# A graph transformer layer: edges begun at attention unit 14, batch norm moved into the last head, layer norm piped into the convolution

## The chip, the cores and the metric

One core of one Trainium2 chip. The metric is the device time of one execution in microseconds (us). Three executions of the kernel before stand beside each other; one more was profiled.

## The reference, cut to what matters

1250 nodes with 512 features, 20000 edges sorted by target. All arithmetic is fp32.

```python
xn = layernorm(x)
x  = x + gat(xn, edges) + mix(xn)          # called x1 in the kernel
x  = x + ffn(layernorm(x))

gat:  h = xn @ W                            # 4 heads of 128
      softmax over the edges of each target, out = sum of weights * h[src], + bias
      (out - mean over nodes) / sqrt(var over nodes + eps) * gamma + beta      # batch norm
mix:  8 heads of 64: q = relu(..), k = relu(..); softmax(q k' / (sum(k) + eps)) v, then @ Wo.T + bo
ffn:  router convolution (3 taps), shared convolution (9 taps), 2 of 10 experts, layer norm
```

## The kernel before, in words

The program has four blocks, one after the other, with a barrier of all engines between them.

Block 1 makes the first layer norm, the features `h` (in `feature_table` in memory), and the sorted place of each edge record (`row_i`).

Block 2 is the long one. Ahead of its loop stand the projections of q, k and v (lines 1082 to 1108). Its loop runs over `TICKS`, in this text called units: unit number `tick` of `MH * NU` = 8 heads x 30. For each unit PE computes one tile of scores two units ahead of its use (`score`, L1030 and L1031), one product with v (`product`, L1043) and, for the next head, one matmul that serves the row maximum (`maximum_logits`, L1006). ACT takes the exponentials (L918), DVE the maxima (L761, L763). In the last head there is no next head, so it has no maxima. A unit has 512 columns in the first 20 of a head's 30 and 256 in the last 10.

Edges are worked in 52 batches of 4 chunks of 128 edges (`NG`, `NB`). Batch g belongs to unit `TICK_OF[g]`, spread evenly from `FIRST_TICK` = 34 to `LAST_TICK` = 228; its steps come at fixed lags behind that (`AT_SPREAD` = 1 up to `AT_PUT` = 11). Every engine runs the same loop over units and holds its own order of work by it, written out by hand; an engine that waits holds back all that stands behind it in its own list.

The edge records reach their order through memory: GpSimd (POOL) sends `CH` = 167 columns of records to `rec_table`, one indirect DMA each (L704), SP waits for all of them and loads them back into `rec_all` at unit `FIRST_TICK - 4` (L676 to L678), POOL turns one column into indices (L707) and then gathers the features of each batch with four indirect DMAs (L717), in a ring of four batches. DVE waits for `rec_all` in the first `spread_logits` (L887) and, inside it, for the gathered features (L793). PE waits for the maximum of one unit before it makes the next (`s_max`, L1003).

After the last unit the last pair of heads is divided by its sums: ACT copies them, SP moves them to memory and back (L627, L636), DVE inverts (`invert`, L773), SP stores and spreads the inverse (L640, L647), DVE multiplies (`normalise`, L778). In the loop this stands at units `end + 5` and `end + 11` to `end + 13`, with `end` = 240 for the last pair.

Block 3 (lines 1137 to 1276) is the batch norm, the output projection and the sum x1. SP loads x again and `wo_t`; POOL gathers the ten tiles of edge sums (L1199) and adds the shifts to x (L1201); PE does 40 matmuls of the projection (L1214), 10 that sum nodes (L1219) and 10 that sum squares (L1223); DVE divides, adds and then waits; POOL scales the ten node tiles (L1205) while DVE adds them to x and takes their statistics (L1257 to L1263).

Block 4 is the feed forward part. Its start: SP loads convolution weights (L1445) and constants; DVE clears `rc_act` and both halves of `yn_t` whole (L1754, L1757); then ten tiles go through DVE `yn` (L1770), PE transposes (L1564), ACT copy (L1699), DVE low half (L1766), while POOL adds `ln_b` to x1 (L1516). DVE then makes the low half of the weights (`split_conv`, L1751), and only after all ten tiles does PE begin the convolution (L1556): 10 portions of 3 taps, each over three spans of columns.

```python
        FIRST_TICK, LAST_TICK = 34, 228
        TICK_OF = [FIRST_TICK + g * (LAST_TICK - FIRST_TICK) // (NG - 1) for g in range(NG)]
...
                        if tick == FIRST_TICK - 4:
                            sp.wait_ge(s_sent, 16 * CH)
                            sp.dma_start(rec_all[:], rec_table.rearrange("(p c) j -> p c j", p=P)).then_inc(s_recs, 16)
...
                            if g == 0:
                                dve.wait_ge(s_recs, 16)
                                step(dve.memset(acc[1], 0.0))
                            spread_logits(g)
```

## Time and profile before

| what | value |
|---|---|
| median of three executions | 1475.2 us (1469.09 to 1478.81) |
| the profiled execution's own time | 1479.63 us |
| its span, first to last instruction | 1477.9 us |
| PE busy | 1218.3 us (82%) |
| DVE busy | 832.9 us (56%) |
| POOL busy | 514.9 us (35%) |
| ACT busy | 338.6 us (23%) |
| mean granted TensorE clock | 0.895 |

The span begins with the first instruction and ends with the last; what lies around it is 1.7 us. Matmuls are pipelined and their ends are modelled, so rows of PE overlap by a little, and the distance from one start to the next is what a matmul costs. The granted clock is a share of full speed: 1.0 is 2.4 GHz, 0.5 is 1.2 GHz.

### The profile page before, as it was taken

To read this page: it belongs to the slowest core of one execution; us is meant where nothing else is said; L and a number is where in the kernel's file an instruction comes from. 1 tells how busy PE (TensorE), PEld (TensorE's weight loads), DVE (VectorE), ACT (ScalarE), POOL (GpSimd) and SP (SyncE) were. 2 spreads that over 40 slices of the span, in tenths; PEclk is the share of its full clock that TensorE was granted. 3 is DMA by queue.
4 is the path that set the end of the run, shared out by engine and by line. 5 is a ranking of instruction groups with operands and counts; after the bars stand their busy time and mean duration, and the time that the engine had idled before them with its cause. 6 is when DMAs were issued, how large, how long until landed. Compare 5 with 4: busy or idle time off the path is not lost. (4 is left out here: it accounts for less than half of the span.)

```text
span 1477.9 us, 18354 instructions
## 1 busy us (share of the span) xinstructions
PE 1218.3 (82%) x6416; PEld 770.6 (52%) x6416; DVE 832.9 (56%) x1922; ACT 338.6 (23%) x708; POOL 514.9 (35%) x522
## 2 busy tenths in 40 slices
PE   2928888898999999999999991943999899999910
PEld 1513443354565656565665660412887788477700
DVE  7994365243778787887867861868001320244445
ACT  0101220233233333423232330022111100034310
POOL 2006777775334444334333421444000027012200
PEclk9968999897889999999889995975999999999965
DMA  9401331425546656675545765203210336079933
GB/s 363 157 22 42 84 87 61 92 45 144 146 127 169 167 138 165 166 177 133 139 121 145 146 113 174 58 0 74 65 43 24 42 114 197 1 261 387 346 105 111
DMA packets 128835, 190.32 MB, mean 129 GB/s; under 512 B 41916, under 2 KB 85612, under 8 KB 124728
## 3 DMA queue, kind: packets, MB, share of 16 engines
q1 hardware_dynamic: 100824, 119.28, 26.8%
q0 software_dynamic: 27344, 68.82, 17.9%
q10 hardware_dynamic: 576, 1.05, 0.3%
q8 instruction: 52, 0.85, 0.2%
q14 instruction: 39, 0.32, 0.1%
HBM read 148.11 MB, written 48.55 MB: 133 GB/s over the span
## 5 line engine op out<-in xcount | busy, mean ns | idle before, releaser
L1043 PE MATMUL summed<-prob,v_now 128*128 128x512 f32 (+1 forms) x480 | 239.5, 583 | 0.2
L704 POOL DMA_INDIRECT rec_table<-rec,row_i x167 | 168.9, 1011 | 159.7 <-issue 159.7
L1030 PE MATMUL logits_mn<-q_twice,k_both 128*128 128x512 f32 (+1 forms) x240 | 173.2, 722 | 0.4 <-ACT prob L918 0.4
L918 ACT ACTIVATE prob<-logits_mn 128x512 f32<-128x512 f32 (+1 forms) x240 | 125.4, 527 | 195.1 <-PE logits_mn L1031 193.0
L717 POOL DMA_INDIRECT xn_t<-feature_table,row_i x104 | 105.5, 1015 | 157.7 <-PE acc_ps L1077 133.1
L717 POOL DMA_INDIRECT feat_c<-feature_table,row_i x104 | 106.3, 1023 | 150.8 <-PE acc_ps L1077 126.5
L761 DVE TENSOR_REDUCE part_max<-logits_nm 128x1 f32<-128x512 f32 x150 | 102.9, 686 | 75.6 <-PE logits_nm L1006 75.6
L1556 PE MATMUL up<-yn_t_hi,w_hi 128*128 128x512 f32 (+1 forms) x360 | 130.1, 361 | 2.9 <-DVE w_lo L1751 2.9
L1556 PE MATMUL up<-yn_t_lo,w_hi 128*128 128x512 f32 (+1 forms) x360 | 129.4, 359 | 0.0
L1556 PE MATMUL up<-yn_t_hi,w_lo 128*128 128x512 f32 (+1 forms) x360 | 129.1, 359 | 0.0
L1006 PE MATMUL logits_nm<-k_both,q_twice 64*128 64x512 f32 (+1 forms) x226 | 96.5, 455 | 28.9 <-DVE part_max L761 21.0
L1088 PE MATMUL logits_mn<-xn_t,att_out 128*128 128x512 f32 (+1 forms) x192 | 81.0, 580 | 42.7 <-PEq L447 30.0
L1751 DVE TENSOR_TENSOR w_lo<-w_f,w_hi 128x1536 fp32r<-128x1536 f32 x10 | 17.5, 1756 | 135.5 <-ACT w_hi L1690 135.5
L1031 PE MATMUL logits_mn<-q_max,k_one 65*128 65x512 f32 (+1 forms) x240 | 89.7, 374 | 0.0
L1006 PEld LDWEIGHTS logits_nm<-k_both,q_twice 64*128 64x128 f32 x226 | 40.6, 193 | 93.5 <-issue 44.4
L1043 PEld LDWEIGHTS summed<-prob,v_now 128*128 128x128 f32 x480 | 77.5, 202 | 21.8 <-issue 19.8
L1088 PEld LDWEIGHTS logits_mn<-xn_t,att_out 128*128 128x128 f32 x192 | 39.5, 209 | 82.2 <-issue 65.1
L1534 POOL DMA_INDIRECT token_table<-yn,x_slot_i x20 | 20.4, 1020 | 175.8 <-DVE x_slot_i L1848 170.1
L845 DVE SCALAR_TENSOR_TENSOR rec<-rec,acc_scale,acc_ps 128x129 f32<-128x129 f32 x208 | 72.3, 348 | 8.8 <-PE acc_ps L1077 3.0
L1556 PEld LDWEIGHTS up<-yn_t_hi,w_hi 128*128 128x128 f32 x360 | 69.4, 193 | 14.3 <-issue 3.3
L1556 PEld LDWEIGHTS up<-yn_t_hi,w_lo 128*128 128x128 f32 x360 | 69.3, 193 | 11.2
L1556 PEld LDWEIGHTS up<-yn_t_lo,w_hi 128*128 128x128 f32 x360 | 69.4, 193 | 11.1
(315 smaller groups left out, 2057.8 us busy)
## 6 DMA issues: line engine op xcount, KB each, us to landing
w_x<-in_experts SPq DMA_DIRECT2D x29, 1025.0 KB, 8.8
acc_table<-rec SPq DMA_DIRECT2D x208, 64.5 KB, 2.9
tok<-token_table SPq DMA_DIRECT2D x29, 256.0 KB, 8.9
q_two<-q_table SPq DMA_DIRECT2D x16, 320.0 KB
token_table<-in_x SPq DMA_DIRECT2D x2, 2500.0 KB, 18.3
k_two<-k_table SPq DMA_DIRECT2D x16, 312.5 KB
x<-in_x SPq DMA_DIRECT2D x6, 768.0 KB, 6.3
w_f<-in_sh_w SPq DMA_DIRECT2D x6, 768.0 KB, 5.0
```

Of the source, the lines that this page charges most:

```text
L704: pool.indirect_dma_start(rec_table, bass.IndirectOffsetOnAxis(ap=row_i[:, c:c + 1], axis=0), rec[:, c, :], None, bounds_check=P * NC - 1, ...
L717: pool.indirect_dma_start(feats[g % NF][:, i, :], None, feature_table, bass.IndirectOffsetOnAxis(ap=src_i[:, c:c + 1], axis=0)).then_inc(s ...
L761: dve.tensor_reduce(part_max[:, t, j:j + 1], bank[:, 0:n], AX.X, ALU.max, negate=True).then_inc(s_max, 1)
L845: dve.scalar_tensor_tensor(out=acc[g % 2][:, i, :], in0=before, scalar=scale[:, c:c + 1], in1=acc_view(i), op0=ALU.mult, op1=ALU.add).then ...
L918: act.activation(prob[0:rows(m), k % 3, 0:n], logits_mn[k % 2][0:rows(m), 0:n], ACT.Exp).then_inc(s_pr, 1)
L1006: ins = pe.matmul(bank[:, r * n:(r + 1) * n], q_twice[b][0:MD, (t + r) * P:(t + r + 1) * P], k_both[b][0:MD, at:at + n], start=True, stop= ...
L1030: pe.matmul(logits_mn[k % 2][0:rows(m), 0:n], k_both[b][:, cols], q_twice[b][:, at:at + n], start=True, stop=False)
L1031: pe.matmul(logits_mn[k % 2][0:rows(m), 0:n], k_one[b][:, cols], q_max[b][:, at:at + n], start=False, stop=True).then_inc(s_mn, 1)
L1043: pe.matmul(summed[:, 0:n], v_now[h % NS][0:rows(m), m, :], prob[0:rows(m), k % 3, 0:n], start=(m == 0), stop=(m == NT - 1)).then_inc(s_pv, 1)
L1088: ins = pe.matmul(logits_mn[bank][:, 0:n], w[:, k, m * P:(m + 1) * P], xn_t[:, k, at:at + n], start=(k == 0), stop=(k == KT - 1))
L1534: pool.indirect_dma_start(token_table, bass.IndirectOffsetOnAxis(ap=slot_i[:, r, t:t + 1], axis=0), yn[:, t, :], None, bounds_check=SLOTS - 1,
L1556: ins = pe.matmul(bank, w, x, start=start and n == 0, stop=stop and n == len(passes) - 1)
```

## The change

1. `FIRST_TICK, LAST_TICK` go from 34, 228 to 14, 200: the 52 batches begin and end earlier and lie a little closer. How and when POOL sends the records is not touched.
2. Block 3 is gone. Its node part moves into the loop's last head: POOL waits for the stored sums, clears the padding rows of x and gathers ten tiles; DVE divides each (`divide`), takes off the mean of the first tile (`centre`), and PE sums nodes and squares of the centred tiles (the variance comes from the mean of squares less the square of the mean, `moments`, `scales`). Three of the four pairs of heads are projected there too (`mix_three`, `add_mixed`), and DVE scales and adds the node tiles (`add_node`). The shift goes into one row, `shift_row`.
3. The last pair's projection and the shift row (`mix_last`), the statistics of x1, the layer norm and the transposes form one pipeline over ten tiles in block 4, and the convolution's first portion starts when five tiles are there; the other transposes stand between its taps and spans.
4. DVE clears only the halo columns of `rc_act` and `yn_t`. Several buffers share storage anew (`late`, `kq_f`, tiles in `feats`, `att_out`, `rec_all`, `v_now`).

```diff
-        FIRST_TICK, LAST_TICK = 34, 228
+        FIRST_TICK, LAST_TICK = 14, 200
+        LAST_PUT = LAST_TICK + 11
+        AT_DIVIDE, AT_CENTRE, AT_MEAN, AT_SQUARE, AT_VAR, AT_PARTIAL, AT_MIX = (LAST_PUT + i for i in (6, 8, 9, 9, 11, 17, 18))
+        AT_MOMENTS = AT_VAR + NT + 1
+        AT_DEVIATION, AT_SCALED = AT_MOMENTS + 1, AT_MOMENTS + 3
...
@@ SP, in the loop over units @@
+                        if tick == FIRST_TICK:
+                            sp.wait_ge(s_v, NT)
+                            sp.wait_ge(s_q, len(QK))
+                            sp.wait_ge(s_ctc, 2)
+                            for i, dst in enumerate(w_o + [wo_last]):
+                                sp.dma_start(dst, a["wo_t"][i * P:(i + 1) * P, :]).then_inc(s_wo, 16)
+                        if tick == LAST_PUT + 1:
+                            sp.wait_ge(s_wide, NG)
+                            sp.wait_ge(s_acc, NC)
+                            sp.wait_ge(s_pv, (MH - 2) * NU)
+                            sp.wait_ge(s_xpad, 1)
+                            sp.dma_start(x1[0:LAST, NT - 1, :], a["x"][(NT - 1) * P:N, :]).then_inc(s_xin, 16)
+                            for t in range(0, NT - 1, 3):
+                                sp.dma_start(x1[:, t:t + 3, :], a["x"][t * P:(t + 3) * P, :].rearrange("(t p) d -> p t d", p=P)).then_inc(s_xin, 16)
+                            for dst, name in ((bias, "gat_bias"), (gamma, "gamma"), (shift_a, "bo"), (shift_b, "beta")):
+                                sp.dma_start(dst, a[name].partition_broadcast(P)).then_inc(s_bnc, 16)
...
@@ POOL, behind the feature gathers @@
+                    pool.wait_ge(s_sum, NG)
+                    for b in range(2):
+                        pool.wait_ge(s_put[b], 16 * GH * len(range(b, NG, 2)))
+                    pool.wait_ge(s_acc, NC)
+                    pool.memset(x1[:, NT - 1, :], 0.0).then_inc(s_xpad, 1)
+                    for t in range(NT):
+                        pool.indirect_dma_start(got[t].rearrange("p h j -> p (h j)"), None, acc_table,
+                                                bass.IndirectOffsetOnAxis(ap=last_i[:, t:t + 1], axis=0)).then_inc(s_node[t], 16)
...
@@ DVE @@
+                    def divide(t):
+                        dve.wait_ge(s_node[t], 16)
+                        w = node_weight[:, t % 2, :]
+                        step(dve.tensor_scalar(w, got[t][:, :, GC], 1e-16, None, ALU.add))
+                        step(dve.reciprocal(w, w))
+                        dve.tensor_tensor(node[t], node[t], w.unsqueeze(2).broadcast_to([P, GH, GC]), ALU.mult).then_inc(s_div, 1)
+                    def scales():
+                        dve.wait_ge(s_dev, 1)
+                        step(dve.reciprocal(scale_bn, scale_bn))
+                        step(dve.tensor_tensor(scale_bn, scale_bn, gamma, ALU.mult))
+                        step(dve.tensor_tensor(mean, mean, scale_bn, ALU.mult))
+                        step(dve.tensor_tensor(shift_row, mean, shift_a, ALU.add))
+                    def add_node(t):
+                        step(dve.tensor_tensor(node[t], node[t], by_node_head(scale_bn), ALU.mult))
+                        dve.wait_ge(s_mixa, t + 1)
+                        step(dve.tensor_tensor(by_node_head(x1[:, t, :]), by_node_head(x1[:, t, :]), node[t], ALU.add))
...
+                        if 0 <= tick - AT_DIVIDE < NT:
+                            divide(tick - AT_DIVIDE)
+                        if 0 <= tick - AT_CENTRE < NT:
+                            centre(tick - AT_CENTRE)
+                        if 0 <= tick - AT_MIX < NT:
+                            add_mixed(tick - AT_MIX)
+                        if tick == AT_MOMENTS:
+                            moments()
+                        if tick == AT_SCALED:
+                            scales()
                         for pair in range(MH // 2):
                             end = (2 * pair + 2) * NU
                             if tick == end + 5:
                                 invert(pair)
                             if end + 11 <= tick < end + 14:
                                 normalise(pair, tick - end - 11)
+                        for t in range(NT):
+                            if tick == max(AT_SCALED + t, AT_MIX + t):
+                                add_node(t)
...
@@ PE, behind product() of the unit @@
+                        if tick == AT_DIVIDE + 1:
+                            sum_first()
+                        if 0 <= tick - AT_MEAN < NT:
+                            sum_nodes(tick - AT_MEAN)
+                        if 0 <= tick - AT_VAR < NT:
+                            sum_squares(tick - AT_VAR)
+                        if 0 <= tick - AT_PARTIAL < NT:
+                            mix_three(tick - AT_PARTIAL)
...
@@ block 4, PE @@
+                    def mix_last(t):
+                        if t >= 3:
+                            pe.wait_ge(s_x, t - 2)
+                        bank = up[3 + t % 3][:]
+                        pe.matmul(bank, att_last[:, t * P:(t + 1) * P], wo_last, start=True, stop=False)
+                        pe.matmul(bank, ones[0:1, :], shift_row[0:1, :], start=False, stop=True).then_inc(s_m, 1)
+                    for t in range(6):
+                        mix_last(t)
...
+                            if n == 0:
+                                for t in TURN_BEFORE[j]:
+                                    turn(t)
+                                    if t + 6 < NT:
+                                        mix_last(t + 6)
...
@@ block 4, DVE @@
+                    for t in range(NT + 6):
+                        if t < NT:
+                            dve.wait_ge(s_m, t + 1)
+                            dve.tensor_tensor(x1[:, t, :], x1[:, t, :], up[3 + t % 3][:], ALU.add).then_inc(s_x, 1)
+                        if 0 <= t - 1 < NT:
+                            dve.wait_ge(s_x, t)
+                            dve.bn_stats(stats[:, t - 1, :], x1[:, t - 1, :]).then_inc(s_xs, 1)
+                        if 0 <= t - 2 < NT:
+                            dve.wait_ge(s_xs, t - 1)
+                            dve.bn_aggr(mv[:, t - 2, :], stats[:, t - 2, :]).then_inc(s_xv, 1)
+                        if 0 <= t - 3 < NT:
+                            dve.wait_ge(s_xd, t - 2)
+                            dve.reciprocal(rstd[:, t - 3:t - 2], std[:, t - 3:t - 2]).then_inc(s_xr, 1)
+                        if 0 <= t - 4 < NT:
...
+                            dve.tensor_scalar(yn[:, u, :], x1[:, u, :], mv[:, u, 0:1], rstd[:, u:u + 1],
+                                              ALU.subtract, ALU.mult).then_inc(s_yn, 1)
+                        if t == 4 or t == 7:
+                            split_conv(t // 7)
+                        if 0 <= t - 6 < NT:
+                            to_columns(t - 6)
```

`TURN_BEFORE` puts the transposes of tiles 0 to 4 ahead of the first span and tile 8 ahead of the second; tiles 5, 6, 7 and 9 stand behind a tap of the first and second span. `sum_first`, `sum_nodes`, `sum_squares` are one matmul of 512 columns each, `mix_three` is three, `mix_last` two. `centre` and `add_mixed` are one DVE operation of 512 columns, `moments` seven.

## Rows read from the trace of the kernel before

**Rows 1.** Timeline, PE: start us, us, engine line operation [idle before <- releaser]
```profile
316.41 0.50 PE L1006 MATMUL logits_nm<-k_both,q_twice 64*128 64x512 f32 x1
...
353.17 0.79 PE L1006 MATMUL logits_nm<-k_both,q_twice 64*128 64x512 f32 x1 [3.73 <-DVE part_max L761]
```

**Rows 2.** Timeline, POOL: records sent, first indices made
```profile
115.07 1.14 POOL L704 DMA_INDIRECT rec_table<-rec,row_i  x1 [106.34 <-issue]
...
336.27 0.98 POOL L704 DMA_INDIRECT rec_table<-rec,row_i  x1 [0.30 <-issue]
342.81 0.55 POOL L707 CAST row_i<-rec_all 128x208 int32<-128x208 f32 x1 [5.57 <-DMA rec_all<-rec_table]
```

**Rows 3.** Timeline, SP's issues: the records loaded back
```profile
338.40 0.36 SPq L678 DMA_DIRECT2D rec_all<-rec_table  x1
```

**Rows 4.** Timeline, DVE: fifteenth maximum of the loop, and the first gathered logits
```profile
313.33 0.63 DVE L763 TENSOR_REDUCE part_max<-logits_nm 128x2 f32<-128x452 f32 x1
...
351.61 0.17 DVE L794 TENSOR_TENSOR logit<-xn_t,rec_all 128x16 f32<-128x16 f32 x1 [3.45 <-DMA xn_t<-feature_table,row_i]
```

**Rows 5.** Windows: stretch, then us and busy (count) by engine, granted clock, DMA
```profile
316.40:349.40 33.00, 32.41 (x119) 17.72 (x118) 11.09 (x18) 14.23 (x27) 21.04 (x23) 1.00 0.37 88
353.20:889.70 536.50, 513.73 (x3599) 324.77 (x3599) 408.73 (x1208) 180.30 (x408) 204.46 (x201) 0.93 0.59 147
...
353.00:375.00 22.00, 21.83 (x49) 12.01 (x50) 10.61 (x29) 5.25 (x10) 8.36 (x9) 0.50 0.47 131
```

**Rows 6.** Timeline, PE: two units of the last head, and the last products
```profile
840.00 0.80 PE L1030 MATMUL logits_mn<-q_twice,k_both 128*128 128x512 f32 x1
...
841.32 0.80 PE L1030 MATMUL logits_mn<-q_twice,k_both 128*128 128x512 f32 x1
...
888.21 1.46 PE L1043 MATMUL summed<-prob,v_now 128*128 128x256 f32 x6
```

**Rows 7.** Timeline, PE in block 3: 40 matmuls of projection, 10 of sums
```profile
920.44 37.35 PE L1214 MATMUL mixed<-w_o,att_out 128*128 128x512 f32 x80 [30.77 <-DMA w_o<-in_wo_t]
957.63 8.75 PE L1219 MATMUL mean_ps<-node,ones 128*128 128x512 f32 x20
```

**Rows 8.** Timeline, DVE: end of block 2 and block 3
```profile
894.55 0.28 DVE L773 RECIPROCAL denominator<-denominator 128x20 f32<-128x20 f32 x1 [5.48 <-DMA denominator<-denominator_table]
901.70 1.63 DVE L778 TENSOR_TENSOR att_out<-att_out,x 128x512 f32<-128x512 f32 x3 [6.87 <-DMA x<-inverse_table]
...
921.91 1.30 DVE L1234 TENSOR_SCALAR node_weight<-got 128x4 f32<-128x4 f32 x1 [17.31 <-DMA got<-acc_table,last_i]
...
978.35 3.35 DVE L1250 RECIPROCAL scale<-scale 128x512 f32<-128x512 f32 x1 [5.87 <-ACT scale L1276]
```

**Rows 9.** Timeline, POOL in block 3: the first gather of edge sums
```profile
918.50 0.96 POOL L1199 DMA_INDIRECT got<-acc_table,last_i  x1 [4.04 <-DMA x<-in_x]
```

**Rows 10.** Timeline, SP's issues in block 3: the first load of x
```profile
905.03 0.36 SPq L1183 DMA_DIRECT2D x<-in_x  x1
```

**Rows 11.** The page's DMA issues: KB each, median us to landing
```profile
acc_table<-rec SPq DMA_DIRECT2D x208, 64.5 KB, 2.9
```

**Rows 12.** Groups of instructions, block 3: additions from PSUM; busy us, mean ns
```profile
L1243 DVE TENSOR_TENSOR x<-x,mixed 128x512 f32<-128x512 f32 x10 | 6.8, 681 | 1.5 <-PE mixed L1214 1.5
```

**Rows 13.** The page's costliest groups: low half of a weight portion
```profile
L1751 DVE TENSOR_TENSOR w_lo<-w_f,w_hi 128x1536 fp32r<-128x1536 f32 x10 | 17.5, 1756 | 135.5 <-ACT w_hi L1690 135.5
```

**Rows 14.** Timeline, DVE in block 4: layer norm of two tiles
```profile
1016.24 0.54 DVE L1770 TENSOR_SCALAR yn<-x,mv_x,f_rstd 128x512 f32<-128x512 f32 x1
...
1019.21 1.64 DVE L1770 TENSOR_SCALAR yn<-x,mv_x,f_rstd 128x512 f32<-128x512 f32 x1
```

**Rows 15.** Timeline, POOL in block 4: shifts added to x1
```profile
1016.65 7.96 POOL L1516 TENSOR_TENSOR x<-x,tok 128x512 f32<-128x512 f32 x6 [14.31 <-DMA sh_w<-in_sh_w]
```

**Rows 16.** Timeline: block 4's first issue on SP, PE's first matmul of the convolution
```profile
1001.91 1.17 SPq L1445 DMA_DIRECT2D w_f<-in_rc_w  x2
...
1033.91 0.77 PE L1556 MATMUL up<-yn_t_hi,w_hi 128*128 128x512 f32 x1 [2.94 <-DVE w_lo L1751]
```

More of the change, by code:

```diff
@@ L947, in round_part, with squares @@
                             act.copy(k_one[b][0:MD, :], k_two[0:MD, :]).then_inc(s_cast, 1)
+                    def squares(t):
+                        act.wait_ge(s_cen, t + 1)
+                        if t >= 2:
+                            act.wait_ge(s_varu, t - 1)
+                        act.activation(square[t % 2].rearrange("p (h c) -> p h c", c=GC), node[t], ACT.Square).then_inc(s_sq, 1)
                     for i, (m, j) in enumerate(QK):
@@ L1080, in sum_messages, with sum_first, sum_nodes, sum_squares @@
                         ins.then_inc(s_sum, 1)
+                    def sum_first():
+                        pe.wait_ge(s_div, 1)
+                        pe.matmul(centre_ps[:], ones[:], node[0], start=True, stop=True).then_inc(s_first, 1)
+                    def sum_nodes(t):
+                        pe.wait_ge(s_cen, t + 1)
+                        n = rows(t)
+                        ins = pe.matmul(mean_ps[:], ones[0:n, :], node[t][0:n], start=(t == 0), stop=(t == NT - 1))
+                        if t == NT - 1:
+                            ins.then_inc(s_mean, 1)
+                    def sum_squares(t):
+                        pe.wait_ge(s_sq, t + 1)
+                        n = rows(t)
+                        pe.matmul(var_ps[:], ones[0:n, :], square[t % 2][0:n, :], start=(t == 0), stop=(t == NT - 1)).then_inc(s_varu, 1)
+                    def mix_three(t):
+                        if t == 0:
+                            pe.wait_ge(s_wo, 16 * KT)
+                            pe.wait_ge(s_norm, 3 * (KT - 1))
+                        if t >= 2:
+                            pe.wait_ge(s_mixa, t - 1)
+                        for k in range(KT - 1):
+                            ins = pe.matmul(mixed[t % 2][:], att_out[:, k, t * P:(t + 1) * P], w_o[k], start=(k == 0), stop=(k == KT - 2))
+                        ins.then_inc(s_mix, 1)
                     for i, (m, j) in enumerate(QK):
```

296 lines of the change are left out of this document (120 added, 176 removed).

## The prediction

> **What bounds the kernel now.** I read the windows first, stage by stage, then the timelines of all engines at the two places that the change touches, and last the groups, for durations. From 353.2 to 889.7 us PE is busy for 513.7 of 536.5 us [rows 5]: the attention loop with its edges is bound by PE, so what is added to PE there is paid, and what only moves inside it is not. The last products start at 888.21 and end at 889.7 [rows 6]; the convolution starts at 1033.91 [rows 16]. These 144.2 us are what the change goes for. In them PE works only through 37.35 us of projection, 8.75 us of node sums and about as much of squares [rows 7]; the rest is one engine waiting for another.
>
> The second place is the start of the edges. POOL sends 167 columns of records, the first at 115.07, the last at 336.27 [rows 2], one every 1.33 us on the mean and never waiting for another engine. SP's load of the records stands at 338.40 [rows 3], POOL has them at 342.81 [rows 2], and DVE has the first batch's features at 351.61, after a wait of 3.45 us [rows 4]. PE stood still for it for 3.73 us, until 353.17 [rows 1]. That matmul is the loop's 37th for the maxima, so unit 37. The edges before begin just when the records allow it, not later.
>
> **The start of the edges.** Unit 15 is where DVE now meets `spread_logits(0)`. Its own fifteenth maximum is the row at 313.33, ended at 313.96 [rows 4]. Nothing that sends or loads the records is earlier: POOL's list ahead of them is the same. So SP waits in unit 10 until 338.40, and DVE in unit 15 until 351.61. Behind SP's wait stand `move_sums(0)` and `(1)`, the new loads of `wo_t` and `load_head(3)`; ACT needs the first of them only in unit 30, so nobody is late through SP. Behind DVE's wait stands the maximum of unit 16, and PE waits for it in unit 17. Unit 17's matmul is the row at 316.41 [rows 1]. PE's next move is then the 353.17 of before, but in unit 17, not 37. What PE did between 316.4 and 349.4, 33.0 us at full clock [rows 5], is now done later: **+33.0**. Nothing can hide it, since all behind it is bound by PE. The old stall of 3.73 us is part of the new one. After it the clock stood at 0.50 for 22 us [rows 5]; a stall ten times as long leaves PE no colder, and the same edge work follows, so I count no difference.
>
> Beside the record load now run 1 MB of `wo_t`, and 1.3 MB of `load_head(3)` that before had gone at unit 18. How much they hold up the first gathers no row shows; nothing to twice the 3.45 us wait is the nearest bound, so **+3** (0 to 7).
>
> Batches every 3.65 units and not 3.80 raise DVE's share, which is 408.7 of 536.5 us [rows 5]; below PE's still. The same batches fit either way: **+2** (-2 to 6) for a few more waits of PE for a maximum.
>
> **The new work of PE in the last head.** `mix_three` is 30 matmuls at 37.35 / 40 = 0.934 us [rows 7], 28.0 us. Sums of nodes and of squares are 10 each at 8.75 us for ten [rows 7], 17.5 us, and the first tile's sum 0.9. Together **+46.4** (44 to 49): in a loop in which PE is never free there is no cover. The edge work that leaves the last head has only moved to earlier heads.
>
> **The wait for the gathered sums.** A unit of the last head without edges takes 841.32 - 840.00 = 1.32 us [rows 6]. Count from the start of unit 210. DVE accumulates the last batch until about 1.7, its four stores are put at 1.8 us to issue and take 2.9 to land [rows 11], 6.4; POOL clears and begins the first gather at about 7.1. Before, the first division came 921.91 - 918.50 = 3.4 us after the gather's start [rows 8, 9], which makes 10.5, then 1.3 us of division: PE gets its first sum at about 12. It asks at unit 218, 8 x 1.32 = 10.6. So it waits 1 to 2 us even undisturbed. But SP issues 2.5 MB of x at the same moment as POOL its gathers. Before, POOL waited for x first and so never met it: x was issued from 905.03 and ended that wait at 918.50 [rows 9, 10]. I take 4 us of wait, and 4 more for the chance that the clock drops after it, as it did for 22 us (11 us lost) after the 3.73 us wait [rows 1, 5]: **+8** (0 to 20). Later units carry 1.32 + 0.93 + 0.88 us of PE work against 1.8 of DVE, so no further wait.
> The Trainium skill (DMA: Bandwidth & Descriptors, section "Queues, rings and completion order") says that each DMA engine takes turns between the queues that have work, packet by packet. By that rule a gather beside x keeps half the engines' time and needs about twice as long, not the whole 13 us of x; the wait would be near 4 us, by the row's whole 13 us near 14. No row here shows the two together.
>
> **From the last product to the convolution.** Before: 889.7 to 903.3 for the chain of the last pair's sums (`normalise` starts 901.70, lasts 1.63 [rows 8]), a block boundary of 1.2 us, block 3, and 32.0 us from 1001.91 to 1033.91 [rows 16].
>
> After, the same chain, but `invert` of the last pair stands at unit 245 behind `add_node(0)` to `(8)`, and these behind `scales`. From the end of PE's `mix_three(7)`: `add_mixed` 0.7, `scales` 3.35 [rows 8] and three operations of 0.73, then nine `add_node` of two such operations, 13.1, and two more `add_mixed`, 1.4: 20.8 us. PE from the same point: two tiles of 2.8, and some 3.4 us of scores and products: 9.0. So `invert` starts 11.8 us after the last product, and before it did 894.55 - 889.7 = 4.9 [rows 8]: 6.9 us later. The chain ends 13.7 + 6.5 = 20.2 after the last product (I take 6.5, since spaced DVE operations run from 0.68). Boundary 1.2.
>
> Then the pipeline. DVE holds, ahead of the fifth `to_columns`: ten additions of 0.68 [rows 12] and ten statistics over as many columns, taken at the same, 13.6; seven layer norms of 0.54 [rows 14], 3.8; two `split_conv` of 1.76 [rows 13], 3.5; five `to_columns` of 0.69, 3.5; small ones, 3. That is 27.4 us. The first tile comes about 3.7 us after the boundary, since two matmuls of 512 columns at half clock take 2 x 1.8. Waits for PE's `mix_last` and `turn` add 3. That makes 34. POOL's additions of `ln_b`, ten of 1.33 [rows 15], start about 15 us in and fall in the midst of it; beside them a layer norm took 1.64 us and not 0.54 [rows 14]. Four of those, **4**: 38 us. Five transposes are still to come inside the convolution, 4 us in all. The weights' low half, on which PE waited last before [rows 16], is made beside the pipeline and long there.
> The Trainium skill (GPSIMD Engine Reference, section "1. Specifications") says that GpSimd shares its SBUF interfaces with VectorE, for VectorE operations in a two-port mode or with two SBUF inputs. By that rule additions from PSUM go free, as in the sum; if every DVE operation were slowed like the row's, the term would be 10.
>
> After: 20.2 + 1.2 + 38 + 4 = 63.4 for 144.2 before: **-81** (-94, if DVE alone sets the pace, 28, no contention, and `invert` isn't late, to -72). What comes after is the same.
>
> **The sum.** 33 + 3 + 2 + 46.4 + 8 - 81 = +11.4 us. The profiled execution's own time, 1479.6, becomes 1491.0. It stands 4.4 us above the median of the runs shown; against 1475.2 the sum gives 1486.6, which I predict.
>
> **The rivals.**
> (a) It does what it says: the edges start at unit 14 without a stall. It would need the records before 313 us; the sends end at 337 [rows 2] and nothing moves them. Price: 36 us less, 1450.6. Chance 0.05.
> (b) The faster tail: no wait at the first sum (-8), `invert` and the pipeline at their lower bounds (-13). 1486.6 - 21 = 1465.6. For it: waits that I put into the pipeline are guesses; against it, each stage there hangs on two other engines. Chance 0.2.
> (c) The slower side, one mechanism: the gathers of sums queue behind the 2.5 MB of x, the first division comes 10 us or more after PE's unit 218, and PE then runs at half clock through the next 20 us. 14 us of wait and 10 of clock for the 8 that I count: +16, 1502.6. It decides from a wait longer than about 6 us. For it: x took 13 us with little beside it [rows 9, 10]. Against it: the gather can interleave. Chance 0.25.
> The forecast itself has 0.5.
>
> **How the numbers follow.** All low ends together give -21, all high ends +44; that both meet is unlikely, so the range reaches from -14 to +34 of the median: 1461 to 1509. A change of 1% (14.8 us) is about what a measurement of this kernel can tell from none. Faster by more: all of (a) and a third of (b), 0.12. Slower by more: all of (c) and a quarter of the forecast, 0.38. Within: 0.50.
>
> **What would show it.** In the new profile: PE without work from about 318 to 353 or a little later, ended by a DVE maximum that follows a wait for gathered features; SP's record load still near 338; loop end near 982 (889.7 + 33 + 3 + 2 + 46.4 + 8); PE waiting for a division at the first sum of unit 218; `invert` some 12 us after the last product; the convolution near 1041. I am wrong in the main step if PE idles for less than 20 us around 320 to 350, and in the tail if the distance from the last product to the first matmul of the convolution is outside 50 to 72 us.

## The result and the profile after

The changed kernel takes 1522.8 us (median of 4 executions, 1519.0 to 1528.9) where the kernel before took 1475.9 beside it: ratio 1.0328, 95% interval 1.0285 to 1.0372. I had forecast 1486.6 with a range of 1461 to 1509: the sign of my sum was right, its size was not, and the time lies outside the range. The profiled execution took 1528.9 us, 49.3 more than the one before; my terms came to +11.4.

I cut both executions at the same points of the program: the restart of PE after its wait for the first batch, the start of unit 210, the last product, the first matmul of the convolution. First the kernel before, windows with busy time of each engine, granted clock, DMA share and GB/s:

```profile
353.20:832.90 479.70, 458.38 (x3120) 286.13 (x3120) 370.42 (x1078) 158.10 (x354) 189.31 (x185) 0.92 0.58 150
832.90:889.70 56.80, 55.35 (x481) 38.64 (x480) 38.31 (x131) 22.20 (x54) 15.15 (x16) 1.00 0.70 123
1033.90:1477.90 444.00, 371.55 (x1894) 282.26 (x1894) 125.15 (x275) 78.87 (x158) 69.93 (x72) 0.92 0.42 141
```

The same view of the changed kernel (PE's column is the second number after the length):

```profile
314.90:356.50 41.60, 0.00 (x0) 0.00 (x0) 2.88 (x6) 0.60 (x1) 27.14 (x29) 0.52 0.47 132
356.50:929.70 573.20, 540.62 (x3597) 341.15 (x3597) 416.58 (x1223) 178.71 (x402) 197.00 (x198) 0.88 0.55 136
929.70:1011.40 81.70, 79.59 (x224) 40.96 (x222) 34.03 (x65) 25.06 (x46) 10.54 (x11) 0.98 0.24 84
1011.40:1034.00 22.60, 0.01 (x1) 0.00 (x0) 15.03 (x24) 0.37 (x1) 0.00 (x0) 0.61 0.15 33
1034.00:1050.00 16.00, 15.95 (x16) 3.99 (x16) 4.12 (x12) 1.58 (x2) 0.42 (x1) 0.50 0.69 170
1050.00:1070.00 20.00, 20.00 (x31) 6.74 (x30) 11.60 (x27) 5.62 (x10) 5.56 (x4) 0.50 0.15 40
1078.90:1527.10 448.20, 374.31 (x1914) 284.56 (x1914) 128.70 (x284) 81.81 (x164) 76.18 (x84) 0.92 0.41 136
```

What the reader is to see:

- **The stall.** PE does nothing for 41.6 us, until 356.5. It restarts 3.4 us later than before (353.17, [rows 1]) with unit 17 instead of 37: 33.0 + 3.4.
- **The loop up to unit 210** takes 573.2 us. Before, units 37 to 209 took 479.7. Units 17 to 36 had taken 33.0 [rows 5], and the edge work that left the last head is 21.4: 56.8 for its 30 units, less 35.4, which the same 30 units take without edge work in b_14_200 of the experiments (row below). They take less than 30 x 1.32 [rows 6], since the last ten units of a head have 256 columns and need 0.67 us each there. That makes 534.1, so **39.1 us are lost here**, where I had put 2. The clock is 0.88 for 0.92.
- **The last head** from unit 210: 81.7 us for 35.4 without the new work, +46.3. I had put 46.4 + 8.
- **The tail**: 67.5 us from last product to convolution for 144.2, and 448.2 behind it for 444.0, since five transposes now lie inside: -72.5. I had put -81.

33.0 + 3.4 + 39.1 + 46.3 - 72.5 = 49.3, the whole difference. The row of b_14_200, from the start of its unit 210 to the end of its last product:

```profile
925.36:960.73 35.37, 34.31 (x121) 20.92 (x120) 0.45 (x2) 16.57 (x33) 0.00 (x0) 1.00 0.08 17
```

The restart is set by the records, as forecast. PE, SP and DVE in the changed kernel, timeline (start, duration, engine, line, operation, idle time ahead):

```profile
314.47 0.40 PE L1159 MATMUL logits_mn<-q_max,k_one 65*128 65x512 f32 x1
356.55 0.79 PE L1134 MATMUL logits_nm<-k_both,q_twice 64*128 64x512 f32 x1 [41.69 <-DVE part_max L818]
```
```profile
336.81 0.34 SPq L713 DMA_DIRECT2D rec_all<-rec_table  x1
```
```profile
354.99 0.18 DVE L851 TENSOR_TENSOR logit<-xn_t,rec_all 128x16 f32<-128x16 f32 x1 [11.52 <-DMA xn_t<-feature_table,row_i]
```

The maximum that releases PE stands in DVE's list right behind this wait for the first gathered features.

**The loss in the loop comes in spells.** I took the start of each unit from the first matmul of `score` and looked for units that are too long. Of the 20 units from 45 to 209 that take over 4.2 us, 12 stand six units after a place where two batches begin 3 units apart and not 4. `TICK_OF` spreads 52 batches over 194 units before (10 such short gaps in 51) and over 186 units after (18 of them). For one of them, unit 74 with the short gap from 65 to 68, the timeline of DVE and PE (rows of the other engines left out):

```profile
515.99 0.68 DVE L835 TENSOR_TENSOR att_out<-att_out,kq_f 128x512 f32<-128x512 f32 x1
...
516.59 0.68 DVE L818 TENSOR_REDUCE part_max<-logits_nm 128x1 f32<-128x512 f32 x1
...
517.20 0.68 DVE L890 TENSOR_TENSOR x<-x,edge_weight 128x512 f32<-128x512 f32 x1
...
517.79 0.68 DVE L860 TENSOR_REDUCE chunk_max<-wide_t 128x4 f32<-128x512 f32 x1
...
519.62 0.69 DVE L835 TENSOR_TENSOR att_out<-att_out,kq_f 128x512 f32<-128x512 f32 x1
...
520.22 0.68 DVE L818 TENSOR_REDUCE part_max<-logits_nm 128x1 f32<-128x512 f32 x1
...
520.96 0.57 PE L1134 MATMUL logits_nm<-k_both,q_twice 64*128 64x512 f32 x1 [1.61 <-DVE part_max L818]
521.46 1.87 PE L1195 MATMUL mine_ps<-pairs,x 128*128 128x8 f32 x8
...
523.26 1.95 PE L1205 MATMUL acc_ps<-feat_c,x 128*32 128x129 f32 x32
...
525.14 2.08 PE L1171 MATMUL summed<-prob,v_now 128*128 128x512 f32 x2
...
526.23 1.42 PE L1158 MATMUL logits_mn<-q_twice,k_both 128*128 128x512 f32 x1
```

DVE's four large steps of a batch stand in its units 1, 4, 7 and 10 (`spread_logits`, `join_max`, `show_weights`, `accumulate`). Between batches 4 units apart no two of them share a unit; with a gap of 3 each meets the one before it of the next batch. Here `show_weights` (L890) and `join_max` (L860) stand together ahead of a maximum (L818), and a `normalise` (L835) comes on top. PE waits 1.61 us for the maximum at 520.22, then falls to the 1.2 GHz level: its products last 2.08 us and its scores 1.42, against 1.10 and 0.80 at 513 us in the same trace. In that same unit `to_edges` and `sum_messages` of two batches meet on PE, at half clock. The unit takes 7.9 us. The granted clock behind the wait, windows:

```profile
521.00:530.00 9.00, 9.00 (x54) 5.84 (x55) 5.87 (x14) 0.81 (x2) 3.57 (x4) 0.62 0.22 57
530.00:540.00 10.00, 9.92 (x69) 5.70 (x67) 8.44 (x26) 3.19 (x7) 4.71 (x5) 1.00 0.90 204
```

The loop has ten waits of PE longer than 1.3 us. In the 7 us after nine of them the clock was 0.51 to 0.76; after one, of 1.36 us at 576.1 us, it stayed at 1.00.

The account, first by the clock of the changed kernel's loop in three windows:

```profile
356.50:375.00 18.50, 16.85 (x52) 10.19 (x53) 9.46 (x30) 3.98 (x11) 4.96 (x6) 0.68 0.38 111
375.00:700.00 325.00, 304.62 (x2118) 193.80 (x2117) 244.25 (x713) 107.59 (x237) 124.41 (x124) 0.91 0.60 150
700.00:929.70 229.70, 219.15 (x1430) 137.16 (x1430) 162.87 (x481) 67.13 (x155) 67.63 (x68) 0.85 0.51 120
```

What the clock withheld, as an estimate, is 18.5 x 0.32 + 325 x 0.09 + 229.7 x 0.15 = 69.7 us here, and was 36.4 before (clocks of 0.50, 0.96 and 0.93 in windows cut at 375 and 600 us); PE idle is 573.2 - 540.6 = 32.6 us, and was 21.3. Together 44.6 more, for the 39.1 to be explained. The clock is printed to two digits, which alone leaves some 3 us open in either loop.

The Trainium skill (TensorE: Matmul & The Clock Gate, section "HAM oscillation — how this bites in real kernels") describes a loop in which each wait of TensorE sends its clock back to half rate, so that the warm-up is paid again after every wait. This trace agrees in nine of the ten waits above; they are only 1.4 to 2.3 us long.

### The profile page after: what moved, and what is told of

Same layout as the page of the kernel before. It is cut to its first block and busy times, and to the rows that moved or that the text cites. A ratio compares the mean times of both kernels' runs of the same rounds, so it can differ in the third digit from the quotient of the medians.

```text
span 1527.1 us, 18415 instructions
## 1 busy us (share of the span) xinstructions
PE 1265.6 (83%) x6438; PEld 793.1 (52%) x6438; DVE 816.1 (53%) x1953; ACT 342.6 (22%) x719; POOL 481.5 (32%) x501
## 5 line engine op out<-in xcount | busy, mean ns | idle before, releaser
L1171 PE MATMUL summed<-prob,v_now 128*128 128x512 f32 (+1 forms) x480 | 249.7, 606 | 0.3 <-ACT raw L1026 0.2
L1158 PE MATMUL logits_mn<-q_twice,k_both 128*128 128x512 f32 (+1 forms) x240 | 181.5, 756 | 0.4 <-ACT prob L1035 0.4
L1134 PE MATMUL logits_nm<-k_both,q_twice 64*128 64x512 f32 (+1 forms) x226 | 100.0, 471 | 77.9 <-DVE part_max L818 72.3
L818 DVE TENSOR_REDUCE part_max<-logits_nm 128x1 f32<-128x512 f32 x150 | 102.7, 684 | 67.5 <-PE logits_nm L1134 67.4
L1171 PEld LDWEIGHTS summed<-prob,v_now 128*128 128x128 f32 x480 | 83.1, 212 | 23.0 <-issue 19.0
L1242 PEld LDWEIGHTS logits_mn<-xn_t,att_out 128*128 128x128 f32 x192 | 39.1, 207 | 83.4 <-issue 66.0
L1158 PEld LDWEIGHTS logits_mn<-q_twice,k_both 128*128 128x128 f32 x240 | 50.8, 212 | 54.2 <-issue 43.8
L1159 PEld LDWEIGHTS logits_mn<-q_max,k_one 65*128 65x128 f32 x240 | 50.9, 212 | 47.9 <-issue 45.2
## 6 DMA issues: line engine op xcount, KB each, us to landing
token_table<-in_x SPq DMA_DIRECT2D x2, 2500.0 KB, 18.5
```

The lines of the kernel that those rows point to most:

```text
L818: dve.tensor_reduce(part_max[:, t, j:j + 1], bank[:, 0:n], AX.X, ALU.max, negate=True).then_inc(s_max, 1)
L1134: ins = pe.matmul(bank[:, r * n:(r + 1) * n], q_twice[b][0:MD, (t + r) * P:(t + r + 1) * P], k_both[b][0:MD, at:at + n], start=True, stop= ...
L1158: pe.matmul(logits_mn[k % 2][0:rows(m), 0:n], k_both[b][:, cols], q_twice[b][:, at:at + n], start=True, stop=False)
L1159: pe.matmul(logits_mn[k % 2][0:rows(m), 0:n], k_one[b][:, cols], q_max[b][:, at:at + n], start=False, stop=True).then_inc(s_mn, 1)
L1171: pe.matmul(summed[:, 0:n], v_now[h % NS][0:rows(m), m, :], prob[0:rows(m), k % 3, 0:n], start=(m == 0), stop=(m == NT - 1)).then_inc(s_pv, 1)
L1242: ins = pe.matmul(logits_mn[bank][:, 0:n], w[:, k, m * P:(m + 1) * P], xn_t[:, k, at:at + n], start=(k == 0), stop=(k == KT - 1))
```

## The experiments

In all of them "before" is the same kernel, run beside them. The names: b_ is the kernel before and a_ the changed kernel, with the units of the first and last batch; c_ and d_ are built from the changed one. There were four series, b_34_220 to a_34_228 (before: 1471.4 us), b_34_238 to a_invert_early (1480.9), a_full_rows to c_34_238 (1470.9) and the two d_ (1474.3), so a difference of times between series is uncertain by up to 10 us.

**1. The early start and the spacing, each alone.** All edits are this line:

```diff
-        FIRST_TICK, LAST_TICK = 34, 228
+        FIRST_TICK, LAST_TICK = 34, 220      # or 14, 200; 14, 218; 34, 238
```

> The kernel before with its batches begun from unit 34 to unit 220 and nothing else: 186 units as in the changed kernel, so 18 places where two batches begin 3 units apart instead of 4, where before had 10. Theory A (each such short gap costs PE 3 to 4 us, by a wait for a maximum and the half clock behind it): 8 more of them, +24 to +32 us, 1500 to 1508. Theory B (my forecast: density costs about 2 us): 1478. Theory C (the loss in the loop comes from the early start, not from the spacing): 1476.

Measured 1504.2 us, ratio 1.0252 (1.0209 to 1.0296). That is 33 us more than before by the medians and 37 by the ratio, for an edit that changes no work, only when it is done. Theory A holds, B (my forecast) and C fall.

> The kernel before with its batches from unit 14 to unit 200: the early start and the spacing of the changed kernel, with the old tail. The stall adds 33 to 38 us in all theories. Theory A (short gaps): another 24 to 32, 1533 to 1546. Theory B: 1511 to 1516. Theory C (early start): as A here, about 1540.

Measured 1547.0, ratio 1.0520 (1.0474 to 1.0566). That is 1 us above theory A's range. Against b_34_220 the early start costs 43 us, where I had expected 33 to 38. Its PE waits 37.57 us and restarts at 353.05.

> The kernel before with its batches from unit 14 to unit 218: exactly 4 units apart, no short gap, with the stall. Theory A: 33 to 38 for the stall, minus 10 short gaps of before at 3 to 4 us: 1476 to 1484. Theory B: 1509 to 1514. Theory C: about 1535 to 1540, since the early start is there.

Measured 1474.2, ratio 1.0041 (1.0003 to 1.0079). The stall is there (36.24 us, restart 353.49) and yet the time is nearly that of before, 2 us below theory A's range: 18 short gaps less than b_14_200 give back 72.8 us, **4.0 us each**.

> The kernel before with its batches exactly 4 units apart, from unit 34 to 238: no short gap, and the last batch 10 units later, so that its last steps run behind the last head. Theory A (a short gap costs 4.0 us, from the two kernels with 18 and with none): minus 40, plus up to 10 for the late end: 1431 to 1446. Theory D (what costs is DVE's mean load in the loop, that falls from 3.80 to 4.00 units for a batch in proportion): the step from 3.65 to 3.80 units gave 33 us, so 0.2 more units give about 40 too, but then the loop must lose evenly, in every unit, and the units behind the old short gaps must stay slow.

Measured 1438.0, ratio 0.9748 (0.9632 to 0.9864): 1.4 to 3.7% faster than before by one number. Not all of it need be the gaps: in its profile PE waits 0.72 us for the first features and not 3.73, the clock is 1.00 and not 0.50 from 353 to 375 us, and unit 45 begins 11.7 us earlier than before. The same stretch of the four kernels with the old tail, windows, in the order b_34_220, b_14_200, b_14_218, b_34_238:

```profile
375.00:800.00 425.00, 397.27 (x2737) 251.57 (x2737) 321.39 (x940) 136.47 (x306) 162.05 (x161) 0.91 0.59 150
```
```profile
375.00:800.00 425.00, 396.04 (x2718) 249.54 (x2719) 316.67 (x924) 137.91 (x304) 159.07 (x158) 0.90 0.58 146
```
```profile
375.00:800.00 425.00, 410.12 (x2971) 254.96 (x2971) 345.98 (x1001) 156.31 (x342) 163.95 (x169) 0.99 0.61 158
```
```profile
375.00:800.00 425.00, 410.87 (x3025) 258.59 (x3025) 348.69 (x1021) 154.85 (x347) 166.56 (x171) 1.00 0.61 158
```

In the same 425 us PE finishes 3025 matmuls and not 2737, while its busy time grows by only 13.6 us: it had work nearly all the time and did it more slowly. DVE is busier where all is well (348.7 for 321.4), so its mean load isn't the cause. PE's waits in these windows, in us in total, times and longest, b_34_220 and b_34_238:

```profile
PE logits_nm L1006 <- DVE part_max L761: 19.6, 22, 2.3
```
```profile
PE logits_nm L1006 <- DVE part_max L761: 7.4, 18, 0.9
```

From the start of unit 45 to that of unit 210, clear of the stall and of the tail, the profiles have 414.0 us (b_34_238) and 414.4 (b_14_218) without a short gap, 449.6 (before) with 8 whose sixth unit lies in the stretch, 484.6 (b_34_220) with 16, 488.0 (b_14_200) and 489.7 (the changed kernel) with 15: 4.4 to 5.0 us each. Unit lengths, from the starts of `score`, units 45 to 209:

| kernel | mean, six after a short gap | mean of the others | longest of the others |
|---|---|---|---|
| changed kernel | 5.6 us (15) | 2.7 | 6.1 |
| before | 5.2 (8) | 2.6 | 5.5 |
| b_34_220 | 5.8 (16) | 2.6 | 4.7 |
| b_34_238 | none | 2.5 | 3.5 |

Theory D wanted an even loss; it falls. The others have long units too, up to 6.1 us in the changed kernel; these I didn't trace one by one.

**2. The new tail outside the last head.** The changed kernel with the batches of before, and with even gaps; `TICKS` is lengthened to hold the tail's units:

```diff
-        FIRST_TICK, LAST_TICK = 14, 200
+        FIRST_TICK, LAST_TICK = 34, 228      # or 34, 238
-        TICKS = MH * NU + 14
+        TICKS = max(MH * NU + 14, AT_SCALED + NT + 1)
```

> The changed kernel with the batches of before (unit 34 to 228, 10 short gaps): no early start, the batch norm and the output projection behind the loop and not in the last head, everything else as changed. If the new order of the tail is worth something without the cover of the last head: PE's loop ends as before, then 5 us for the last sums, 13 us for x, about 24 us of DVE for ten tiles, 14 us for the scales and additions, then 45 us as in the changed kernel, 105 for 144: 1437. If it is worth nothing outside the last head: 1470 or more.

Measured 1475.5, ratio 1.0016 (0.9979 to 1.0053): no difference, so the case of 1470 or more and not that of 1437. In its profile (an execution of 1462.6 us) PE waits 10.97 us for the first division and 15.12 for the centred tiles, then works off sums and projection in a row, and `mix_last` starts 18.28 us after the last projection.

> The changed kernel's tail behind the loop, with batches 4 units apart from unit 34 to 238. Against the same tail with ten short gaps (1475.5 median, 1460.9 span in its profile) theory A gives minus 40 for the gaps and plus 10 to 15 for the ten later units, since this tail hangs on the last sums: 1445 to 1455. If the tail is worth the same as the old one wherever it isn't covered by the last head, it comes out level with b_34_238 or above it.

Measured 1439.1, ratio 0.9756 (0.9639 to 0.9872), level with b_34_238, as the second case had it, and below the 1445 to 1455 of the first. Put behind the loop, the new tail is worth about nothing. What it saves in the changed kernel, 72.5 us of tail for 46.3 paid in the last head, it saves because its node part stands in the last head, and for that the batches must end early.

**3. The tail's two own prices.**

> The changed kernel with the second matmul of mix_last (one row of ones by shift_row) left out: the shift of the batch norm and of the bias is not added. Theory (PE at half clock paces the first six tiles, two matmul pairs of 2.0 us each): the first matmul of the convolution comes 12 to 20 us earlier after the last product, total 1503 to 1511. Rival (DVE's ten layer norms pace it, as my forecast had it): 0 to 5 us.

```diff
-                        pe.matmul(bank, att_last[:, t * P:(t + 1) * P], wo_last, start=True, stop=False)
-                        pe.matmul(bank, ones[0:1, :], shift_row[0:1, :], start=False, stop=True).then_inc(s_m, 1)
+                        pe.matmul(bank, att_last[:, t * P:(t + 1) * P], wo_last, start=True, stop=True).then_inc(s_m, 1)
```

Measured 1502.2 (1493.0 to 1508.3), ratio 1.0197 (1.0102 to 1.0292). This kernel leaves out the shift of the batch norm and of the bias. From the last product to the convolution it takes 49.7 us (995.3 to 1045.0) for 67.5: 17.8 less, where 12 to 20 were expected, and the clock comes back at 1022 us, some 4 us after the block's start. Its profile also shows what sets the restart of the edges: PE ran at half clock ahead of the stall (a product of 2.07 us at 338.47, for 1.10 at full clock), got further behind, waited only 15.69 us and restarted within 0.6 us of the same point:

```profile
357.08 0.79 PE L1134 MATMUL logits_nm<-k_both,q_twice 64*128 64x512 f32 x1 [15.69 <-DVE part_max L818]
```

> The changed kernel with the last pair's invert moved from behind add_node(8) to before add_node(4), nothing else. If its late place is what lengthens the chain behind the last product: invert at 5 to 6 us after the last product and not 12.4, block 4 begins 4 to 7 us earlier, total 1516 to 1519. If the additions that are then behind it set the end of the block: 0 to 2 us.

```diff
-                            if tick == end + 5:
+                            if pair < MH // 2 - 1 and tick == end + 5:
                                 invert(pair)
...
+                        if tick == MH * NU:
+                            invert(MH // 2 - 1)
```

Measured 1515.8 (1514.5 to 1516.6), ratio 1.0277 (1.0185 to 1.0370). That is 7 us under the changed kernel, but the intervals of the two ratios overlap, so what the edit does is read from the profile. `invert` starts 5.2 us after the last product (12.4 in the changed kernel), the block 17.0 (22.6), the convolution 61.0 (67.5).

> The changed kernel with the second matmul of mix_last over all 128 rows (all ones by shift_row, which scales() multiplies by 1/128 first) in place of one row: the same number of columns for TensorE, and one DVE operation of 0.7 us more. Theory E (matmuls of one row don't bring the clock back: PE was busy without a gap from 1034 to 1070 us and stayed at 0.50): the clock is back within about 5 us of the block's begin, the convolution starts 10 to 17 us earlier after the last product, total 1506 to 1513. Rival F (the second matmul's own time is what a_no_shift took away, and the clock came back for want of it, or for another reason): the distance shrinks by less than 4 us.

```diff
-                        pe.matmul(bank, ones[0:1, :], shift_row[0:1, :], start=False, stop=True).then_inc(s_m, 1)
+                        pe.matmul(bank, ones[:], shift_row, start=False, stop=True).then_inc(s_m, 1)
...
                         step(dve.tensor_tensor(shift_row, mean, shift_a, ALU.add))
+                        step(dve.tensor_scalar(shift_row, shift_row, 1.0 / P, None, ALU.mult))
```

Measured 1512.2 (1509.9 to 1519.5), ratio 1.0305 (1.0242 to 1.0369), which by itself can't be told from the changed kernel's 1.0328. The distance to the convolution can: 54.6 us (1005.7 to 1060.3), 12.9 less. PE after the start of the block, windows:

```profile
1028.40:1031.00 2.60, 2.55 (x3) 1.18 (x4) 0.77 (x6) 1.28 (x1) 0.42 (x1) 0.50 0.31 86
1031.00:1034.00 3.00, 3.00 (x8) 1.38 (x7) 1.01 (x2) 0.00 (x0) 0.00 (x0) 0.91 1.16 313
1034.00:1050.00 16.00, 13.72 (x38) 6.43 (x37) 13.17 (x28) 5.15 (x9) 3.80 (x3) 0.89 0.62 147
```

The clock is back in some 3 us, where the changed kernel stayed at 0.50 for 36 us with PE busy throughout (its rows from 1034 to 1070 above). More rows are multiplied, in less time. Theory E holds, F falls.

**4. Is it the short gap or what meets in it?** Gaps of 3 throughout, with the old steps and with the steps spread out:

> The changed kernel with full rows and the early invert, batches from unit 34 exactly 3 units apart to unit 187, steps of a batch at their old units. Every gap is short. Without any cost of short gaps the sum is 1522.8 - 43 (stall) - 72 (18 gaps) - 12 (full rows) - 6 (invert) = 1390. Theory A in its plain form (4.0 us a gap) adds 51 x 4 = 204, 1594; if the loss has a ceiling, since PE can at worst run the loop at half clock or wait for DVE in one unit of three, still 1480 or more. Theory D (only the mean load of DVE counts, which is then 3 x 0.68 + 6.7 = 8.8 us in three units of PE, about 10 to 11): under 1420.

```diff
-        FIRST_TICK, LAST_TICK = 14, 200
+        FIRST_TICK, LAST_TICK = 34, 187      # and TICKS as in a_34_228, the edits of a_full_rows and a_invert_early
```

Measured 1670.3, ratio 1.1366 (1.1293 to 1.1439), 280 us above the 1390 without any cost of gaps. That is 5.5 us a gap, even more than 51 x 4 us; the ceiling that I had thought possible wasn't there. All four large steps of DVE now fall in one unit of three.

> The same, 3 units apart, with the steps of a batch moved so that no unit holds more than two of DVE's: join_max in unit 5 and not 4, exponents 7 (6), show_weights 8 (7), accumulate 12 (10), the steps of PE and ACT between them accordingly, and a third buffer for mine. Theory A': it isn't the short gap that costs but that spread_logits, join_max, show_weights and accumulate of different batches meet in one unit of DVE; spread out, the cost goes: 1390 to 1415. If the density itself costs (DMA, POOL or DVE's mean load): as c_34_187.

```diff
-        AT_SPREAD, AT_WIDE, AT_JOIN, AT_MINE, AT_COPY, AT_SCALE = 1, 3, 4, 4, 5, 6
-        AT_TARGET, AT_EXPO, AT_WEIGHT, AT_SHOW, AT_SUM, AT_ADD, AT_PUT = 6, 6, 7, 7, 9, 10, 11
+        AT_SPREAD, AT_WIDE, AT_JOIN, AT_MINE, AT_COPY, AT_SCALE = 1, 3, 5, 5, 6, 7
+        AT_TARGET, AT_EXPO, AT_WEIGHT, AT_SHOW, AT_SUM, AT_ADD, AT_PUT = 7, 7, 8, 8, 10, 12, 13
...
-        LAST_PUT = LAST_TICK + 11
+        LAST_PUT = LAST_TICK + 13
...
-            mine = [in_x1(b).rearrange(by_head, c=NB, h=GH) for b in range(2)]
+            mine = [in_x1(b).rearrange(by_head, c=NB, h=GH) for b in (0, 1, 7)]      # used as mine[g % 3]
```

Measured 1466.0, ratio 0.9964 (0.9933 to 0.9996): 204 us less at the same spacing, but not 1390 to 1415. So it isn't the spacing but what falls together. No unit holds more than two of DVE's large steps now; `join_max` and `show_weights` of two batches still share one, and so do `to_edges` and `sum_messages` on PE, so neither of these pairs alone makes the loss. The edit moves steps of PE and ACT too, so by itself it doesn't tell whose meetings cost. The waits point to DVE: in the changed kernel's loop 24.8 of PE's 32.6 idle us are for its maxima (L818). Whether the meetings on PE add to the loss stays open. DVE's waits from 360 to 800 us show what is left (us in total, times, longest):

```profile
DVE logit L851 <- DMA feat_c<-feature_table,row_i: 13.9, 4, 5.5
DVE logit L851 <- DMA xn_t<-feature_table,row_i: 12.8, 4, 6.2
```

`sum_messages` frees a buffer in unit 10 of its batch and `spread_logits` of the fourth batch after wants it filled in unit 13.

> c_34_187_phased with a fifth buffer for features (in free rows of x1), so that the gather of a batch starts three units earlier. If DVE's late features cause the rest: DVE's waits for gathers of 26.7 us go, PE's half-clock spells with them, 1415 to 1440. If density itself costs: 1455 or more.

```diff
-                     for b in range(2)] + [f[:] for f in feat_c]
+                     for b in range(2)] + [f[:] for f in feat_c] + [x1[:].rearrange("p t d -> p (t d)")[:, 5 * D:5 * D + NB * FW].rearrange("p (c j) -> p c j", c=NB)]
...
+            mine = [in_x1(b).rearrange(by_head, c=NB, h=GH) for b in range(2)] + [shift_row.rearrange(by_head, c=NB, h=GH)]
...
+                    pool.wait_ge(s_v_out, NT)
```

Measured 1435.2, ratio 0.9738 (0.9676 to 0.9800): 31 us for the fifth buffer, within the 1415 to 1440 of the first case. The waits for features are gone.

> d_five with turn_wide in unit 4 of a batch and not 3, so that PE no longer asks for wide_t while DVE is still reading it (16.7 us of waits). If that is the last of the losses: 1390 to 1415, PE's clock in the loop 0.97 or more. If it only moves the wait to join_max: as d_five.

```diff
-        AT_SPREAD, AT_WIDE, AT_JOIN, AT_MINE, AT_COPY, AT_SCALE = 1, 3, 5, 5, 6, 7
+        AT_SPREAD, AT_WIDE, AT_JOIN, AT_MINE, AT_COPY, AT_SCALE = 1, 4, 5, 5, 6, 7
```

Measured 1457.8, ratio 0.9868 (0.9798 to 0.9938): 22 us slower than d_five, so I was wrong. PE's waits for `chunk_max` became waits for maxima (360 to 900 us; first d_five, then this one):

```profile
PE wide_t L1183 <- DVE chunk_max L861: 15.9, 20, 1.1
...
PE logits_nm L1138 <- DVE part_max L819: 3.2, 8, 0.5
```
```profile
PE logits_nm L1138 <- DVE part_max L819: 24.0, 24, 1.4
```

The totals of PE's idle time are nearly alike, 38.0 and 37.0 us, but the clock was 0.95 in d_five and 0.91 here. Why these waits bring the clock down more than those isn't settled.

**5. The best of it.** a_34_238 with the full rows:

> The kernel a_34_238 with the full rows. Theory E: 8 to 14 us under a_34_238 (1439.1), so 1425 to 1431. Rival F: 1436 to 1440.

Measured 1428.8, as theory E had it; ratio 0.9693 (0.9605 to 0.9781) against before: 3.1% faster, and 6% faster than the changed kernel. From a_34_238 the two times alone don't tell it apart, but its distance from the last product to the convolution is 127.8 us and that of a_34_238 140.4, 12.6 less, as in a_full_rows.

## Why the prediction was wrong

**The step that failed is the density of the batches**: "Batches every 3.65 units and not 3.80 raise DVE's share [...] The same batches fit either way: +2 (-2 to 6)". It measured +33 to +37 alone (b_34_220) and 39.1 in the trace of the changed kernel. I compared mean busy times of DVE and PE, but `TICK_OF` is made of whole units: the mean of 3.65 is 33 gaps of 4 and 18 of 3, and at a 3 DVE's steps of different batches fall into one unit, PE waits for the maximum behind them, and the clock falls. The signs were in the old trace: clock 0.93 over the loop [rows 5], which I took as given instead of asking which spells it was made of. Ten of them stood there already.

**The stall** was right, mechanism and size: 33.0 + 3 forecast, 33.0 + 3.4 in the trace. Between kernels it came out at 36 (b_14_218 against b_34_238) and 43 us (b_14_200 against b_34_220). By the ratios, the first of these is 43 as well. That DVE waits for the records whatever PE does was right too. So was a small term for the new loads: b_14_200, which starts as early but has no load of `wo_t` there, restarts at 353.05, the changed kernel at 356.55. Its size, 3 for 3.4, came from a bound, so that it hit was luck.

**The new work of PE in the last head** came out at 46.3 us with its wait, for 54.4 forecast. The wait was 1.97 us and not 4, and the clock behind it was back after two units:

```profile
943.97 1.60 PE L1212 MATMUL wide_t<-xn_t,ones 128*128 128x512 f32 x2 [1.97 <-DVE xn_t L910]
```

From the first gather to the first division it took 942.81 - 936.88 = 5.9 us beside the loads of x, for 3.4 without them [rows 8, 9]; so the gathers weren't queued behind x, which takes rival (c) away. The Trainium skill (DMA: Bandwidth & Descriptors, section "Queues, rings and completion order") says that the engines take turns between queues; from that I had estimated a gather about twice as long. The trace agrees that the two run side by side, and with 5.9 for 3.4 us it lies below that estimate.

The work itself was priced a little too high. The 0.934 us for a matmul of the projection came from a row [rows 7] whose first 5.6 us ran at a clock of 0.50. At full clock three take 1.72 + 0.86 us, so 0.86 each, and 51 of them make 43.9; with the wait that is 45.9 of the 46.3. "In a loop in which PE is never free there is no cover" held: a late unit of the last head takes 3.25 us, which is 0.67 of its own work, as in b_14_200, and 2.58 of projection. The starts of two scores after each other, first b_14_200, then the changed kernel:

```profile
956.16 0.47 PE L1030 MATMUL logits_mn<-q_twice,k_both 128*128 128x256 f32 x1
...
956.83 0.47 PE L1030 MATMUL logits_mn<-q_twice,k_both 128*128 128x256 f32 x1
```
```profile
999.56 0.68 PE L1158 MATMUL logits_mn<-q_twice,k_both 128*128 128x256 f32 x1
...
1002.81 0.68 PE L1158 MATMUL logits_mn<-q_twice,k_both 128*128 128x256 f32 x1
```

**The tail** was forecast at -81 and gave -72.5. `invert` was 12.4 us after the last product (11.8), the block began at 22.6 (21.4). The pipeline took 44.9 us for my 38: I had half clock for the first tile alone, but PE stayed there until about 1070 us, through eight of the ten tiles of `mix_last`, 4.0 us a tile for the first six, and set the pace in place of DVE. The 4 us that I had for layer norms beside POOL were not there: of the eight that stand ahead of the convolution, seven took 0.53 us.

**Luck.** The last head came out 8.1 us below its forecast and the tail 8.5 above it, and these two errors cancel. So nearly the whole miss, 37.9 us of profiled time, is the 37.1 of the density.

The rivals: (a) didn't happen. (b) and (c) weren't it either; the cause of the miss was in none of my cases, and my range held no room for it. The two signs of being wrong that I had named, an idle time under 20 us and a tail outside 50 to 72 us, watched terms that held; none watched the loop between them. The low ends of my terms add up to -19 and not -21, and the high ends to +43 and not +44, which changes nothing in the range given.

## What to carry to other kernels

In a schedule of whole units, look at the smallest gap and at what coincides in it, never at the mean; then look where in the old trace the clock dips, and at which units. A start moved ahead of its data costs all that the waiting engine would have done since. Work moved into a loop in which the engine is always busy is paid in full; price it from rows at the clock it will have there, and the loop's own units from rows of the same size.

## What the hardware showed that I had not expected

- Waits of PE of 1 to 2 us, of which most, not all, are followed by a spell at half clock, and some 4 us of lost time for each short gap: with none of the short gaps the clock stood at 0.99 to 1.00 from 375 to 800 us, with 18 of them at 0.90 to 0.91.
- PE busy without a gap, alternating a matmul of 128 rows with one of a single row (for 24 us nothing else, then with three transposes between), stayed at 1.2 GHz for 36 us. With 128 rows in both it was back at 2.4 GHz in some 3 us. I don't know more of the cause than these two kernels show.
- An edit that issues not one instruction more or less, b_34_220 to b_34_238, moved the time by 66 us, or by 74 if each is compared with the kernel before in its own series.
